# Moving the first norm of the graph two on from the attention layers to the second head group

**Profile.** One profiled execution on the slowest core, in us unless ns is written; L12 is line 12 of the kernel. 1 busy time (PEld: TensorE's weight loads), 2 busy tenths in 40 slices (PEclk: granted clock), 3 DMA queues, 4 the chain that ended last, 5 costly groups with the idle time before them and its releaser, 6 DMA issues.

```text
span 2615.0 us, 44116 instructions
## 1 busy us (share of the span) xinstructions
PE 2241.3 (86%) x13502; PEld 1097.9 (42%) x13502; DVE 2001.4 (77%) x6179; ACT 1252.9 (48%) x1587; POOL 1512.6 (58%) x1534
## 2 busy tenths in 40 slices
PE   4683658998989898998989898989999998989898
PEld 2342435335633355325633464335533563336422
DVE  6557647888798889887898889888888768745663
ACT  5411313466336733575336733674347623572254
POOL 4447777757767576757677576757675776100000
PEclk9885788999999999999999999999999999998999
DMA  6457348844675457645684558544783358210100
GB/s 130 80 83 83 82 59 107 89 113 78 75 107 89 94 71 111 95 112 72 72 111 93 105 66 108 86 111 72 103 92 90 64 50 107 15 55 3 34 17 9
DMA packets 119831, 208.85 MB, mean 80 GB/s; under 512 B 40594, under 2 KB 66324, under 8 KB 119588
## 3 DMA queue, kind: packets, MB, share of 16 engines
q0 software_dynamic: 48800, 100.04, 38.2%
q1 hardware_dynamic: 60036, 70.77, 8.9%
q10 hardware_dynamic: 10752, 35.13, 4.3%
HBM read 171.84 MB, written 8.39 MB: 69 GB/s over the span
## 4 chain that ended last, share of the span: by engine, by line
PE 55%; DVE 20%; issue 11%; ACT 9%; POOL 2%; DMA 2%; ACTq 1%; DVEq 0%; SPq 0%; POOLq 0%
PE ps L1909 8%; PE ps L1780 8%; PE ps L1896 7%; PE ps L1872 7%; PE ps L1898 7%; PE ps L1614 4%; DVE U L912 3%; ACT U L1333 3%; PE ps L1818 3%; PE ps L1820 2%; POOL rows L496 2%; DVE rows L709 2%; ACT U L1319 1%; DVE rows L712 1%; PE ps L1542 1%
## 5 line engine op out<-in xcount | busy, mean ns | idle before, releaser
L496 POOL DMA_INDIRECT rows<-hscr,idx x1525 | 1511.3, 991 | 718.8 <-issue 524.2
L1333 ACT ACTIVATE U<-ps 128x1024 f32<-128x1024 f32 x512 | 521.5, 1023 | 339.4 <-PE ps L1898 329.1
L920 DVE CUSTOM_DVE_ANT_0 junk<-ps,mb 128x512 bf16<-128x512 f32 x768 | 510.9, 691 | 128.1 <-PE ps L1872 119.4
L1896 PE MATMUL ps<-U 99*128 99x512 bf16 x1024 | 390.1, 381 | 10.4 <-ACT U L1319 7.0
L1898 PE MATMUL ps<-mT,identbig 128*128 128x512 fp8e4 x1024 | 388.8, 380 | 0.0
L1872 PE MATMUL ps<-U 96*128 96x512 bf16 x768 | 292.8, 381 | 21.5 <-DVE mxp L920 9.7
L1909 PE MATMUL ps<-U,vaug 128*17 128x512 f32 x2048 | 270.0, 598 | 38.9 <-ACT U L1333 38.2
L1703 PE MATMUL ps<-identb,onesb 128*128 128x512 bf16 (+1 forms) x1224 | 277.0, 364 | 1.8 <-ACT U L1267 1.8
L1780 PEld LDWEIGHTS ps<-haug,U 128*128 128x128 f32 x2048 | 272.8, 207 | 3.5
L1780 PE MATMUL ps<-haug,U 128*128 128x131 f32 x2048 | 274.1, 293 | 0.0
L833 DVE SCALAR_TENSOR_TENSOR U<-U,dcs,ps 128x1024 f32<-128x1024 f32 x128 | 163.3, 1277 | 112.1 <-PE ps L1820 83.8
(11 more groups left out here) (226 smaller groups left out, 3029.3 us busy)
## 6 DMA issues: line engine op xcount, KB each, us to landing
adjk<-in_adj SPq DMA_DIRECT2D x64, 512.0 KB
adjm<-in_adj ACTq DMA_DIRECT2D x64, 512.0 KB
rows<-hscr,idx POOLq DMA_INDIRECT x1525
U<-parts SPq DMA_DIRECT2D x720, 32.0 KB
x<-in_x SPq DMA_DIRECT2D x8, 512.0 KB, 4.4
hscr<-hA SPq DMA_DIRECT2D x8, 512.0 KB, 4.4
out_x<-U SPq DMA_DIRECT2D x8, 512.0 KB
U<-parts ACTq DMA_DIRECT2D x48, 32.0 KB
```

The costliest lines, as they stand in the source:

```text
L496: pool.indirect_dma_start(out=rows[:, t % 2, k * C:(k + 1) * C], out_offset=None, in_=hscr[par][:, :], in_offset=bass.IndirectOffsetOnAxis ...
L920: V.tensor_tensor_reduce(out=junk[:, n * HALF:(n + 1) * HALF], in0=ps[:, MXB + n, :], in1=mb[:, t, n * HALF:(n + 1) * HALF], scale=1.0, sc ...
L1333: A.activation(PT3[:, n % 2, 2 * m:2 * m + 2, :], ps[:, 2 * m:2 * m + 2, :], ACT.Exp).then_inc(p_ready.sem, 1)
L1896: M(o, stackk[0:KS, h, k * P:(k + 1) * P], stackq[0:KS, h, ih * HALF:(ih + 1) * HALF], start=True, stop=False)
```

**Starting point.**

| what | value |
|---|---|
| median of 3 runs | 2613.83 us (2611.7 to 2616.61) |
| profiled execution: its time, its span | 2616.93 us, 2615.0 us |
| PE busy | 2241.3 us, 86% |
| DVE busy | 2001.4 us, 77% |
| ACT busy | 1252.9 us, 48% |
| POOL busy | 1512.6 us, 58% |
| chain that ended last | PE 55%, DVE 20%, issue 11%, ACT 9% |
| gathers on POOL (L496) | 1525 of 991 ns |

**Computes.**

```python
h = jnp.maximum(_layernorm(x, axis=-1), 0.0)
x = x + _L0_gnn_ref(adj, h, ...)   # first 25 neighbours of each node: gather rows of h, max, linear, relu
h = jnp.maximum(_layernorm(x, axis=-1), 0.0)
x = x + _L1_gnn_ref(h, adj, ...)   # additive attention, elu
h = jnp.maximum(_layernorm(x, axis=-1), 0.0)
x = x + _L2_gnn_ref(h, adj, ...)   # additive attention
h = jnp.maximum(_layernorm(x, axis=-1), 0.0)
x = x + _L3_gnn_ref(h, adj, ...)   # 8 heads of attention under the adjacency mask
```

**Modification.** VectorE's statistics of graph n's first norm move from behind tile 1 of the first layer to ahead of the maxima of head group 1 (the second), and its scales from behind tile 3 of that layer to between the two heads of the group. ScalarE's eight applications move from behind tiles 1, 2, 5 and 6 of the second layer to behind the exponentials of slots 8 to 11 of head group 1, two tiles each. On the SP queue the store of `hA` goes behind the loads of the heads' stacks and of adjacency tile 6.

```diff
@@ SP, both
                     for t in range(2, T - 2):
                         load_adj(n, t)
-                    store_h(n, par)
                 load_stacks(g)
                 if n is not None:
-                    for t in range(T - 2, T):
-                        load_adj(n, t)
+                    load_adj(n, T - 2)
+                    store_h(n, par)
+                    load_adj(n, T - 1)
@@ VectorE, beside_first
                     elif jt == 1:
                         if is_first(g):
                             beside(fold_rows, 1, 0)
-                        ahead(stats_A, par)
+                        pass
...
                             beside(lists, 3, 1 - par, ROUNDS + 4)
-                        ahead(scales_A)
@@ VectorE, stages
                 beside(reduce_rows, 5)
-                head_max(g, 1, lambda: beside(finish_rows, 5, 1 - par))
+                ahead(stats_A, par)
+                head_max(g, 1, lambda: (beside(finish_rows, 5, 1 - par), ahead(scales_A)))
@@ ScalarE, bits_second
                         ahead(adj_T, 3, ABANK)
-                    else:
-                        for t in {1: (0, 1), 2: (2, 3), 5: (4, 5), 6: (6, 7)}[jt]:
-                            ahead(norm_A, par, t)
@@ ScalarE, stages
-                exps(g, 1, lambda half: bits_heads(5, half))
+
+                def norms(half):
+                    bits_heads(5, half)
+                    if half in (8, 9, 10, 11):
+                        ahead(norm_A, par, 2 * half - 16)
+                        ahead(norm_A, par, 2 * half - 15)
+
+                exps(g, 1, norms)
```

**Predicted.** TensorE was taken to set the pace. Per graph, 1.6 + 2.4 + 0.3 - 2.3 = 2.0 us; over six graphs 12 us, of which 10 were taken: 2624 us, slower, range 2606 to 2636 us.

**Outcome.** New time over old: 1.0349, so slower.

The kernel after takes 2703.99 us (median of 4 runs, 2702.25 to 2706.21) against 2612.86 us for the kernel before beside it: 1.0349 times as long, 95% interval 1.0336 to 1.0362. It is 91 us slower; the forecast was 2624 us.

What follows compares the result with a forecast made beforehand.

Steps and rivals of the forecast that it cites:

- TensorE's two waits for VectorE: Second head group: statistics ahead of the first maximum add 1.6 us, scales between the heads 2.4 us more, a graph.
- That a wait costs its own length: Second head group: TensorE's added waits entered the sum at their own lengths, 1.6 and 2.4 us a graph.
- I expect the gather's slack to hold: Store of the normed rows and the gather behind it: both come later, but no cost was expected.
- The gain in the first attention layer: Taking the norm out returns at most TensorE's waits for transposed adjacency (1.34 us) and key (0.99 us), about 2.3 us a graph.
- The second attention layer: TensorE has no wait behind ScalarE's applications there, so removing them returns nothing.
- The applications among the exponentials: Second head group, ScalarE: the applications placed among the exponentials may cost 0.3 us a graph.
- strongest way to the other side: Head-group stalls are absorbed by existing waits; only the first layer's two waits go, 14 us, giving 2600 us; faster: chance 0.18.

**Why the prediction was wrong.**

The cause of the 91 us is shown by taking it apart. Half is VectorE's statistics and scales, set down where TensorE is waiting for row maxima: a copy of that work alone, added to the kernel before, costs 49 us. The other half is the store of the normed rows, moved some 126 us later in the stage (222 instead of 97 us after the start of the stage that was read): with the statistics and scales put back where they were and the store left late, the kernel loses 41.5 us against the kernel before; with them left in the head group and the store 25 us earlier in the stage, 40 us of the 91 come back. The direction was forecast, 2624 us; the size was not.

- **TensorE's two waits for VectorE: right.** The forecast had 1.6 us more in front of the first maximum of the second head group and 2.4 us more between its two heads, because the two banks that hold scores for VectorE hide no more. Measured in the stage that was read: from 0.76 to 2.30 us, which is 1.5 more, and 2.57 us.
- **That a wait costs its own length: wrong.** The forecast priced the two waits at 4.0 us a graph. The stretch of the later head groups, from the end of the first group's maxima to the division by the row sums, became 8.3 us longer on the mean (136.3 to 144.6). The longer waits are 4.1 us of it. Behind them the granted clock stood at about 0.5 for 3 us or more, where it had been 1.00. With useless matmuls put into the two waits the clock stayed at 1.00 and 3.7 us a stage, 24 us in all, came back.
- **"I expect the gather's slack to hold": wrong, and the dearest step.** No row was read for it. In the kernel before, GpSimd's first gather came 87 us after the store was issued, and in the course of the gather GpSimd waited once more, some 17 us, for a buffer to be emptied. A store 126 us later used up both. GpSimd stood waiting for it 39 us a stage. Four gathered tiles later, VectorE's reduction between the two attention layers waited up to 5.7 us for its rows, and TensorE with it. The stretch from the first layer's end to the second layer's start grew from 15.5 to 19.4 us on the mean, and the second layer behind it from 39.7 to 42.1 us. With the applications and the store earlier, the stretch was 15.5 us again.
- **What the forecast had no term for: a loop.** With the late store, GpSimd waits for the store and, four tiles later, VectorE for GpSimd, stage after stage. From the first gather to VectorE's reduction of the fourth gathered tile it took 136 us, with the statistics and scales moved and with them put back (161 us in the kernel before, where the rows lay ready). What differs is the way from that reduction through the heads to the next store and gather: 166.6 us, and 158.2 us with the statistics and scales put back; the stages took 303.0 and 294.2 us. That work lies on this way, ahead of the store, so it lengthens the loop as well; that is how the two costs add. This is read from the traces; no run changed the loop alone.
- **The gain in the first attention layer: the term was mis-sized.** The forecast took two waits from one stage, 1.34 us for the transposed adjacency and 0.99 us for the key, as what each of six stages would give back, 2.3 us. The first of them stood at that size only in the stage that was read; in one other it was 0.2 us, and in the rest it does not show. The key's wait was about 1 us in five stages and fell to 0.4 to 0.5 us. The stretch of the layer's tiles is only 0.3 us shorter on the mean, and in the runs of this study it varied by more than that.
- **The second attention layer: neither borne out nor refuted.** The forecast took nothing for eight applications less on ScalarE. In the kernel after, the late reduction hides whatever they give. With the store earlier and no reduction late, the layer took 39.0 us against 39.7, a difference within the spread of single stages (38.8 to 40.3 us in the kernel before).
- **The applications among the exponentials: right to within what can be told.** With the statistics and scales put back and the applications left in the head group, the head groups took 137.1 us against 136.3, where 0.3 was forecast.

The sum was 2.0 us a graph. It would have been 15.4 us (303.0 less 287.6 us a stage): 8.3 in the head groups, 3.9 in front of the second layer, and the rest in and behind that layer.

The prediction's strongest way to the other side, that waits already there absorb the new ones, did not come about: the head groups became longer by the new waits and more.

**What to carry to other kernels.**

Work moved off one stretch has to be read at its landing place, in the order of the instruction queue: here a few microseconds on an engine that was idle a quarter of the time cost their full length where TensorE waited just there, and about as much again as its clock fell. When a producer moves, follow its product: read how long it lies ready before the consumer takes it, and what the consumer waits for afterwards; together they are the slack, to be compared with how much later the product comes. Where the consumer's result comes round to the producer in the next turn, look for slack on the whole way round: where there is none, everything on it counts in full. A saving read from one turn of a loop should be looked up in the other turns before it is multiplied.

**What the runs showed of the hardware.**

A wait of TensorE of 2.3 or 2.6 us in the middle of dense matmuls was followed by a granted clock of 0.50 to 0.51, its lower level of 1.2 GHz, for some 3 us, after which it was full again; a wait of 0.76 us at the same place of the kernel before was followed by 1.00. All twelve such waits of the kernel after (2.2 to 2.6 us) ended so. It is not certain, though: with the applications earlier, one wait of 2.19 us at the same place was followed by 1.00, the other eleven by half the clock. Matmuls of 512 columns started every 0.43 us in the slow stretch and every 0.22 us otherwise. The Trainium skill's page "TensorE: Matmul & The Clock Gate", section "Wait — 56ns, not 53.3ns?", gives 426.7 and 215.7 ns for back-to-back matmuls of that size at the two clocks; the trace agrees.

Busy time can grow without more work: TensorE's rose by 41 us with the same 13,502 matmuls, so a higher busy time beside an unchanged count is a sign to look at the granted clock.
